# A four-layer graph network on one core: ends of attention runs joined in part inside the loop, codes compared from PSUM, unused matmuls on TensorE

**Profile.** The page is one execution under the profiler, slowest core; times in us unless marked ns, Lnnn a source line. Parts: engine busy times, 40 slices in busy tenths (PEclk is TensorE's granted clock), DMA queues, the critical chain, the costliest instruction groups (busy, mean ns, idle before and its releaser), DMA issues.

```text
span 4466.2 us, 55560 instructions
## 1 busy us (share of the span) xinstructions
PE 2621.6 (59%) x15225; PEld 2281.3 (51%) x15226; DVE 1916.1 (43%) x4693; ACT 332.3 (7%) x949; POOL 2680.5 (60%) x2751
## 2 busy tenths in 40 slices
PE   5587665476763666657744447733334666466654
PEld 3477664466662666643444444433334656455654
DVE  5554333333333343436555656422225443444335
ACT  0000000000000000013200003300000000000000
POOL 0567771777752777740377770277774777577770
PEclk7555555555555555558755557855555777566665
DMA  1122220322211222316722225611111111111110
GB/s 31 39 61 59 55 50 16 69 58 53 58 32 47 56 56 55 65 31 258 265 52 52 52 45 213 261 27 26 26 26 27 30 31 28 26 28 28 26 26 8
DMA packets 201415, 273.75 MB, mean 61 GB/s; under 512 B 116897, under 2 KB 118457, under 8 KB 188821
## 3 DMA queue, kind: packets, MB, share of 16 engines
q0 software_dynamic: 87552, 94.95, 12.8%
q1 hardware_dynamic: 113769, 177.57, 11.9%
HBM read 161.45 MB, written 110.86 MB: 61 GB/s over the span
## 4 chain that ended last, share of the span: by engine, by line
POOL 56%; issue 20%; PE 14%; DVE 7%; DMA 2%; POOLq 0%; ACT 0%; SPq 0%; DVEq 0%; ACTq 0%
POOL ring L620 32%; POOL ring L602 24%; PE ps L1070 6%; PE ps L887 1%; PE ps L816 1%; PE ps L993 1%; PE ps L928 1%; PE ps L806 1%; DVE onehot L1265 0%; DMA gat_nodes<-ends_table 0%; DVE arena L1378 0%; PE ps L851 0%; PE ps L960 0%; PE ps L930 0%; DMA gat_table<-gat_nodes 0%
## 5 line engine op out<-in xcount | busy, mean ns | idle before, releaser
L602 POOL DMA_INDIRECT ring<-gat_table,idx_now x1248 | 1195.9, 958 | 627.5 <-issue 379.1
L993 PE MATMUL ps<-ring,onehot 128*128 x3328 | 691.4, 395 | 975.2 <-DMA ring<-rel_table,idx_now 508.8
L993 PEld LDWEIGHTS ps<-ring,onehot 128*128 128x128 f32 x3328 | 656.9, 302 | 1015.7 <-issue 1015.7
L620 POOL DMA_INDIRECT ring<-rel_table,idx_now x782 | 748.2, 957 | 603.7 <-ACT idx_now L751 366.1
L928 PE MATMUL ps<-arena 128*128 128x80 f32 x2496 | 857.8, 447 | 75.3 <-issue 56.6
L620 POOL DMA_INDIRECT ring<-x_table,idx_now x694 | 703.5, 1014 | 292.8 <-issue 210.6
L928 PEld LDWEIGHTS ps<-arena 128*128 128x128 f32 x2496 | 680.9, 333 | 84.6 <-issue 84.6
L930 PEld LDWEIGHTS ps<-pick_ends,arena 128*88 128x88 f32 x2496 | 516.3, 267 | 0.0
L930 PE MATMUL ps<-pick_ends,arena 128*88 (+1 forms) x2496 | 467.1, 258 | 0.0
L1259 DVE TENSOR_SCALAR onehot<-iota,node_of,count 128x128 f32<-128x128 f32 x832 | 224.6, 371 | 402.0 <-PE ps L993 394.5
L1357 DVE TENSOR_REDUCE arena<-ps 128x128 f32<-128x384 f32 x156 | 86.9, 557 | 480.9 <-PE ps L910 480.9
(11 more groups left out here) (278 smaller groups left out, 2368.2 us busy)
## 6 DMA issues: line engine op xcount, KB each, us to landing
arena<-node_rows SPq DMA_DIRECT2D x208, 256.0 KB, 3.3
rel_table<-arena SPq DMA_DIRECT2D x48, 1056.0 KB, 4.0
rel_table<-arena SPq DMA_DIRECT2D x48, 1024.0 KB, 3.9
ring<-gat_table,idx_now POOLq DMA_INDIRECT x1248, 2.5
ring<-rel_table,idx_now POOLq DMA_INDIRECT x782, 2.5
ring<-x_table,idx_now POOLq DMA_INDIRECT x694, 2.5
arena<-in_L_gnn_W SPq DMA_DIRECT2D x4, 1040.0 KB, 8.8
gat_nodes<-ends_table SPq DMA_DIRECT2D x3, 1000.0 KB, 5.6
```

The lines of the kernel that those rows point to most:

```text
L602: pool.indirect_dma_start(out=ring[:, b, k, :], out_offset=None, in_=gat_table, in_offset=bass.IndirectOffsetOnAxis(ap=idx_now[:, 2 * b + ...
L620: pool.indirect_dma_start(out=rows[:, b * HALF + k, :], out_offset=None, in_=table, in_offset=bass.IndirectOffsetOnAxis(ap=idx_now[:, b, k ...
L993: ins = pe.matmul(flat[:, bass.ds(to[k], D)], onehot[:, q, k, :], rows_flat[:, bass.ds(row[k], D)], start=False, stop=False, skip_group_ch ...
```

**Old kernel.**

| | before |
|---|---|
| median of 3 runs | 4460.27 us (4452.44 to 4466.14) |
| the profiled execution's own time | 4468.04 us |
| its span in the profile | 4466.2 us |
| PE, PEld, DVE, ACT, POOL busy | 2621.6, 2281.3, 1916.1, 332.3, 2680.5 us |
| POOL's share of the chain that ended last | 56% |
| issues of gathers: attention, relational, mixed | 1248, 782, 694 |
| mean granted TensorE clock (share of full speed) | 0.575 |
| DVE comparison of a run's nodes, 128x2048 (line 1378), mean | 2284 ns |
| DVE copy of 128x512 f32 out of PSUM (line 1565), mean | 692 ns |
| DVE one-hot of 128x128 (lines 1257 and 1259), mean | 301 to 371 ns |

**Task.**

```python
def gat_layer(x, src, dst, W, a_src, a_dst, b):      # three of these, H = C = 8, self loops added
    h = (x @ W).reshape(N, H, C)
    e = leaky_relu((h * a_src).sum(-1)[src] + (h * a_dst).sum(-1)[dst], 0.2)
    m = segment_max(e, dst)
    ex = exp(e - m[dst])
    alpha = ex / (segment_sum(ex, dst)[dst] + 1e-16)
    return segment_sum(h[src] * alpha[:, :, None], dst).reshape(N, 64) + b
x = layernorm(x + gat(relu(gat(relu(gat(x))))))
# two relational layers: mean over the edges of one type (65 types) into a node, times that type's matrix
x = layernorm(x + relational(relational(x)))          # h -> relu(conv(h)) + relu(h @ res_W + res_b)
x = layernorm(x + (1 + eps) * x + segment_sum(x[src], dst))
agg = segment_sum(x[src] * edge_weight[:, None], dst)
z = relu(bn(relu(bn((agg + x) @ W1 + b1)) @ W2 + b2))
x = layernorm(x + z)
```

**Change tried.**

- Attention: the ends of the first 312 steps (EARLY) are joined inside the loop, in iterations 21 to 24, and only those of the last 104 after it. The gains of the early part are spread to 80 rows by ten DMAs from ScalarE, those of the late part by one matmul. The first three scatters wait for the early part alone.
- The comparison of a run's nodes moves ahead of the second sum of the looked-up values, and the transpose of the maxima waits for it.
- The node tables have a partition's 25 rows side by side, so that stores and the read-back are contiguous; the lists of sources are renumbered for it at the start.
- Bias and relu of the first two attention layers are applied by ScalarE as it copies the turned nodes of the next projection out of PSUM; the projection's input is made in two parts, of 12 and 13 tiles.
- Mixed rounds: ScalarE copies the codes of a group into a bank of PSUM, in f32, and VectorE compares from there.
- TensorE runs matmuls whose results are not used: 12 that add zeros ahead of the last sums of an attention layer, 40 of 512 columns ahead of the next projection, 16 ahead of the last four half-runs of every other round, 10 and 16 ahead of the two last projections.

The core of the diff:

```diff
+SCAN, COPY, ADD = 21, 22, 24
...
-        gains = gat_nodes[0:HEADS, TILES * (D + HEADS):TILES * (D + HEADS) + 4 * STEPS].rearrange("p (n s) -> p n s", n=4)
+        gains = gat_nodes[0:HEADS, at_gains].rearrange("p (n s) -> p n s", n=4)
+        row_gains = gat_nodes[0:MSG, at_gains].rearrange("p (n s) -> p n s", n=4)
+        run_end = small[0:HEADS].rearrange("p a n -> p (a n)")[:, 0:STEPS]
+        late_gains = ps[0:MSG, 5, 0:4 * ENDS].rearrange("p (n s) -> p n s", n=4)
+        late_turned = ps[0:ENDS, 6, 0:MSG]
+        codes_ps = ps[:, 7, 0:QUAD * P]
...
                 body(b, b, 0, True)
-            with eng.Fori(1, BLOCKS) as j:
+            with eng.Fori(1, BLOCKS - 1) as j:
                 with (before(j) if before else ExitStack()):
                         body(j * DEEP + b, b, j, False)
-            for b in range(2):
-                body(BLOCKS * DEEP + b, b, BLOCKS, False, b == 1)
+            for i in range((BLOCKS - 1) * DEEP, ITERS):
+                body(i, i % DEEP, i // DEEP, False, i == ITERS - 1)
...
                 r.table_ready.wait(sp, 1)
-                sp.dma_start(gat_table.rearrange("(t p) f -> p t f", p=P), ht).then_inc(r.table[0].sem, 16)
+                sp.dma_start(gat_table.rearrange("(p t) f -> p t f", t=TILES), ht).then_inc(r.table[0].sem, 16)
                 r.ends_written.wait(sp, 64)
-                sp.dma_start(u, ends_table[0:TILES * P, :].rearrange("(t p) c -> p t c", p=P)).then_inc(r.ends_back.sem, 16)
+                sp.dma_start(u, ends_table[0:TILES * P, :].rearrange("(p t) c -> p t c", t=TILES)).then_inc(r.ends_back.sem, 16)
...
                     pool.wait_ge(end_rows_out, 1)
-                r.ends_ready.wait(pool, 1)
                 for b in range(4):
+                    r.ends_ready.wait(pool, 2 if b == 3 else 1)
                     pool.indirect_dma_start(
...
-            def project(pj):
+            def project(pj, bias=None):
                 for g, (t, n) in enumerate(GROUPS):
-                    act.copy(xT[:, g % 2, 0:n, :], ps[0:D, 5 + g % 2, 0:n * P].rearrange("p (a n) -> p a n", n=P))\
-                       .then_inc(pj.xT.sem, 1)
+                    o, turned = xT[:, g % 2, 0:n, :], ps[0:D, 5 + g % 2, 0:n * P].rearrange("p (a n) -> p a n", n=P)
+                    if bias is None:
+                        act.copy(o, turned).then_inc(pj.xT.sem, 1)
+                    else:
+                        act.activation(o, turned, ACT.Relu, bias=bias).then_inc(pj.xT.sem, 1)
...
                     first = isinstance(i, int) and i == 0
+                    if isinstance(i, int) and i == COPY:
+                        spread_gains()
+                    if isinstance(i, int) and i == ADD:
+                        r.ends_T.wait(act, 1)
+                        act.copy(ends_out[:, 0:3, :], early_turned[:, :, HEADS:]).then_inc(r.ends_ready.sem, 1)
                     r.less_max.wait(act, i * 2 + 2)
+                def spread_gains():
+                    r.chained.wait(act, 1)
+                    act.activation(gains[:, :, 0:EARLY], gains[:, :, 0:EARLY], ACT.Exp).then_inc(r.gained.sem, 1)
+                    r.gained.wait(act, 1)
+                    for c in range(C):
+                        act.dma_start(row_gains[HEADS + c:HEADS + D:C, :, 0:EARLY], gains[:, :, 0:EARLY]).then_inc(r.gains_spread.sem, 16)
+                    for k in range(2):
+                        at = HEADS + D + k * HEADS
+                        act.dma_start(row_gains[at:at + HEADS, :, 0:EARLY], gains[:, :, 0:EARLY]).then_inc(r.gains_spread.sem, 16)
                 ends_kept(ITERS - 1)
-                r.chained.wait(act, 1)
-                act.activation(gains, gains, ACT.Exp).then_inc(r.gained.sem, 1)
-                r.ends_T.wait(act, 1)
-                act.copy(ends_out, ps[0:ENDS, 6, 0:4 * MSG].rearrange("p (b c) -> p b c", b=4)[:, :, HEADS:]).then_inc(r.ends_ready.sem, 1)
+                r.chained.wait(act, 2)
+                act.activation(gains[:, :, EARLY:], gains[:, :, EARLY:], ACT.Exp).then_inc(r.gained.sem, 1)
+                r.ends_T.wait(act, 2)
+                act.copy(ends_out[:, 3, :], late_turned[:, HEADS:]).then_inc(r.ends_ready.sem, 1)
                     act.copy(idx_now[:, b, :], idx[:, bass.ds(j * HALF, HALF)]).then_inc(r.staged.sem, 1)
-                for b in range(PARTS):
-                    load(b, b, b > LAG)
-                with act.Fori(1, LOADS // PARTS) as i:
+                def put_codes(g, a, loaded):
+                    r.codes_in[a].wait(act, loaded * 16)
+                    r.tile_hot.wait(act, g * TILES - TILES)
+                    act.copy(codes_ps, codes[:, a, :]).then_inc(r.codes_now.sem, 1)
+                def eight(i, last):
                     for b in range(PARTS):
-                        load(i * PARTS + b, b, True)
+                        n = b // QUAD
+                        if r.mixed and b % QUAD == QUAD - 1 and not last:
+                            put_codes(i * 2 + (n + 2), n % 2, i + (n + 1))
+                        load(i * PARTS + b, b, not (isinstance(i, int) and i == 0 and b <= LAG))
+                if r.mixed:
+                    put_codes(1, 1, 1)
+                eight(0, False)
+                with act.Fori(1, LOADS // PARTS - 1) as i:
+                    eight(i, False)
+                eight(LOADS // PARTS - 1, True)
                 load(LOADS - 1, 0, True)
...
                     t, n = GROUPS[g]
+                    if t == FIRST_TILES and pj.parts == 2:
+                        pj.inp.wait(pe, 2)
                     if g >= 2:
                     ins.then_inc(pj.mm.sem, 1)
+            busy_rhs = iota_k[:].rearrange("p n k -> p (n k)")[:, 0:4 * P]
+            def keep_busy(n, bank=7):
+                for _ in range(n):
+                    pe.matmul(ps[:, bank, :], ident_h[:], busy_rhs, start=True, stop=True, skip_group_check=True)
+            def add_nothing(n):
+                for _ in range(n):
+                    pe.matmul(ps[:, 0, 0:PERBANK * PITCH], ident_h[:], nothing[:, 0:1].broadcast_to([P, PERBANK * PITCH]),
+                              start=False, stop=False, skip_group_check=True)
                     r.scanned.wait(pe, i + 1)
+                    r.hot.wait(pe, i + 1)
                     pe.transpose(maxima_ps, seg_max, ident[:]).then_inc(r.maxima_T.sem, 1)
+                def turn_ends():
...
+                    r.joined.wait(pe, 1)
+                    for b in range(3):
+                        ins = pe.transpose(early_turned[:, b, :], joined[:, b * ENDS:(b + 1) * ENDS], ident[0:MSG, 0:MSG])
+                    ins.then_inc(r.ends_T.sem, 1)
+                    r.ends_ready.wait(pe, 1)
                             r.ends_kept.wait(pe, i)
+                        if isinstance(i, int) and i == ADD - 1:
+                            turn_ends()
                     for k in range(HALF):
                         turn_maxima(i)
+                        add_nothing(12)
                         return
-                r.gained.wait(pe, 1)
-                for n in range(3):
-                    ins = pe.matmul(ps[0:MSG, 5 + n, 0:STEPS], spread[:], gains[:, n, :], start=True, stop=True)
-                ins.then_inc(r.spread.sem, 1)
-                r.through.wait(pe, 1)
-                pe.matmul(ps[0:MSG, 5, 0:STEPS], spread[:], gains[:, 3, :], start=True, stop=True).then_inc(r.spread.sem, 1)
-                r.joined.wait(pe, 1)
-                for b in range(4):
-                    ins = pe.transpose(ps[0:ENDS, 6, b * MSG:(b + 1) * MSG], joined[:, b * ENDS:(b + 1) * ENDS], ident[0:MSG, 0:MSG])
-                ins.then_inc(r.ends_T.sem, 1)
+                r.gained.wait(pe, 2)
+                pe.matmul(late_gains, spread[:], gains[:, :, EARLY:], start=True, stop=True).then_inc(r.spread.sem, 1)
+                r.joined.wait(pe, 2)
+                pe.transpose(late_turned, joined[:, EARLY:], ident[0:MSG, 0:MSG]).then_inc(r.ends_T.sem, 1)
+                if r.layer < 2:
+                    keep_busy(40)
                         look(half + 1, (half + 1) % 2)
+                    if half == LOADS - 1:
+                        keep_busy(16)
                     add(half, half % 2, 0, 16 * HALF * (LOADS // PARTS) + 16 * SHORT if half == LOADS - 1 else None)
                 eight(LOADS // PARTS - 1, True)
+                keep_busy(16)
                 for half in range(LOADS - 1, HV):
...
             for l, pj in enumerate(bns):
+                keep_busy(16 if l else 10)
                 project(3 + l, pj, y, D)
...
             done(v.scalar_tensor_tensor(rel_of[:], tmp_s, -float(REL), rel_ps, ALU.mult, ALU.add))
-            done(v.tensor_copy(src_idx[:], src_ps))
+            then(v.tensor_copy(src_idx[:], src_ps))
+            then(v.tensor_scalar(count[:].bitcast(I32), src_idx[:], P - 1, None, ALU.bitwise_and))
+            then(v.scalar_tensor_tensor(tmp_s, count[:].bitcast(I32), float(TILES * P - 1), tmp_s, ALU.mult, ALU.add))
```

(139 more changed lines are left out.)

18 lines of the change are left out of this document (5 added, 13 removed).

**After the run.** The kernel now needs 3.1% less time.

The changed kernel took 4329.25 us (median, 4319.18 to 4329.59 us) against 4463.2 us (4452.44 to 4474.37 us) for the one before on the same chip: ratio 0.9694, 95% interval 0.9666 to 0.9723, or some 3.1% faster. The profiled executions span 4466.2 and 4317.4 us, 148.8 us apart.

| stretch | before | after | difference |
|---|---|---|---|
| start to the first gather | 123.3 | 116.1 | -7.2 |
| the three attention layers, to the first expansion matmul | 1916.2 | 1842.3 | -73.9 |
| the two relational layers, to the first gather of the mixed rounds | 1364.1 | 1359.3 | -4.8 |
| the two mixed rounds, to the landing of their last gather | 953.9 | 909.6 | -44.3 |
| last sums, two projections, norms | 108.7 | 90.1 | -18.6 |

The account below looks back on a forecast made before the run. POOL was taken to set the pace away from the stage ends, and one chain at an attention layer's end. The terms 35 + 74 + 12 + 5 - 3 = 123 us gave 4337 us, range 4295 to 4395.

Parts of the forecast that it names:

- The comparisons from PSUM free POOL: Mixed rounds: comparisons from PSUM slow to some 650 ns but leave POOL alone; 57 ns on 694 issues, 35 us taken.
- The end of an attention layer is one chain: Attention layers' ends: everything there is one chain; shortening it saves 21 us three times and 5.5 us twice, 74 in all.
- ends, to the start of the read-back: Attention layer's end: 104 columns left instead of 416 save 12 us, three of four scatters going early save 4.
- contiguous read-back and table store: Attention layer's end: the contiguous read-back and the table store together give about 4 us a layer.
- bias, relu, split: Attention layers' ends: bias, relu and the split save 5.5 us twice, 11 us.
- comparison off the chain of the last two steps, less turning and unused matmuls: Attention layer's end: the 2.3 us comparison leaves the chain, 3 us less; turning early ends and unused matmuls cost 2 back.
- last 32 sums: Attention layer's end: the forecast put 0 on these sums.
- The clock at the ends of the other rounds and in the projections: Last sums of four rounds: sixteen unused matmuls raise the clock for part, 3 us each, 12; projections some 5.
- Setup: Start of the kernel: added setup costs 3 us.
- The strongest case against: Mixed rounds: comparisons from PSUM take 1.5 us, VectorE sets the pace, 264 us against 88 saved, 4636 us; slower 0.03.

**Why the prediction held in its total, and where its steps missed.**

The kernel is 134 us faster for three main reasons: most of the joining of the ends moved from behind the loop into it, comparisons that read from PSUM no longer hold back POOL's issues, and the unused matmuls raise TensorE's clock for the last sums and the two last projections. In the traces the attention layers are 73.9 us shorter, the mixed rounds 44.3 and the part behind the last gather 18.6. Each of the three was undone alone:

| part put back | time lost, timed | by the traces | in the forecast |
|---|---|---|---|
| early ends joined after the loop | 50 us | 61 us | 48 (3 x 16), less a share of the 2 a layer for turning them and for unused matmuls |
| codes compared in bf16 from SBUF | 38 us | 45 us | 35 |
| no unused matmuls | 22 us | 35 us | 17, less the other share of those 2 a layer |

The first row is more than the move won over the kernel before: put back, the two parts are joined one behind the other, which takes 30.6 us in layer 2 where the one join of the kernel before took 25.2. Against that kernel the chains show 15.5 us a layer. If the parts are added all the same, the timed ones leave some 26 us (0.0306 - 0.0085 - 0.0050 - 0.0112 = 0.0059 of 4463), and those of the traces next to nothing. The layout of the tables, the move of bias and relu, the split of the projection's input and the moved comparison were not run by themselves. What the chains show of the layout and of bias, relu and the split is in the table below, 2.1 us a layer and 5.6 us in each of two.

**The comparisons from PSUM free POOL: right.** The step was that POOL paces the mixed rounds, that VectorE's comparisons from SBUF to SBUF lengthen its issues, and that slower comparisons from PSUM would cost nothing. They took 738 ns instead of the 650 I estimated, and it did not matter: VectorE was busy for 277 of the 436 us of the first mixed round and for 299 of the 436 us of the second. The mean issue fell from 1014 to 955 ns. With the codes in bf16 in SBUF it was 1019 ns and the kernel 38 us slower, and with f32 codes in SBUF 1154 ns and 124 us slower, although the comparison itself then took only 476 ns. The loss lies in single issues that wait for a run of back-to-back comparisons: of the 62 runs that overlap an issue, 27 held one beyond 1.15 us in the kernel before, all 62 with f32 codes in SBUF, and 2 with the codes in PSUM. Of the 27 issues held in the kernel before, 13 ended 0.12 us after the run did, with a length of 2.27 us in one of them, and 10 ended 0.82 us after it. The Trainium skill names a cause in "SBUF — State Buffer", in the section "SBUF: two separate sides": while VectorE runs an operation in a mode that uses two ports, GpSimd is locked out and cannot write its DMA descriptors. The Trainium skill's "VectorE: DVE Perf Modes", in the section on the 2×_2P mode, says that this mode needs SBUF, since PSUM has one read port. The traces agree with both as to the source of the operand: 1154 ns and 1019 ns from SBUF, 955 ns from PSUM. They name neither the mode of an instruction nor what POOL was writing, and 35 of the 62 runs from SBUF in the kernel before held back no issue; that part stays open.

**The end of an attention layer is one chain: right in the sum, wrong in its terms.** The forecast was 21 us a layer and 5.5 more in the first two, 74 in all, and the stretch is 73.9 us shorter. In layer 2, by the chains:

| term | forecast | traces |
|---|---|---|
| ends, to the start of the read-back | 12 + 4 | 25.2 to 9.7 us: 15.5 (joins 19.1 to 7.4, scatters 6.2 to 2.3) |
| contiguous read-back and table store | 4 | 5.63 to 4.70 and 5.78 to 4.65 us: 2.1 |
| bias, relu, split | 5.5 | landing of the read-back to the projection, 14.9 to 9.2 us: 5.6 |
| comparison off the chain of the last two steps, less turning and unused matmuls | 3 - 2 = 1 | 2 lost (27.2 us of the whole layer less the other terms) |
| last 32 sums | 0 | 12.2 to 6.2 us: 5.9 |

The steps that missed are those of the last two rows and of the read-back and store. I let the comparison of 2.2 us leave the chain of both last steps; in the last iteration it stayed there, because the transpose of the maxima was made to wait for it. I took the 12 unused matmuls for a pure cost. They overran (4.44 us on the chain), but the clock rose during them and the 32 pairs of sums behind them ran in 6.2 us instead of 12.2. Without any unused matmuls each layer was 4.0 to 4.2 us longer. And the store and read-back, which I took 4 us off, gave 2.1. That the total of 74 came out was luck: the clock gave 5.9 us a layer that I had at nothing, and the comparison with the unused matmuls and the read-back with the store fell short by 3 and 2 us.

**The clock at the ends of the other rounds and in the projections: right in kind, mis-sized in both.** I took 3 us from the last sums of each of the four rounds behind the attention layers, 12 us. It is nothing measurable in the first relational round, where the sums still wait for one-hots and look-ups, and 2 to 4 us in the other three. The clock did not hold through all of them: in the six traces with unused matmuls the last 64 sums of the program took 10.5 to 11.9 us, for 13.9 us in both traces without. I took some 5 us for the projections. The two last ones went from 18.6 and 18.4 us to 11.1 and 10.7 us, 15 us in all, in the profiled execution. In two more traces, with the same unused matmuls ahead of these two, the clock fell back in the middle of the last one, which took 15.6 and 15.7 us, so that there the two gain some 10 us. The two of the attention layers gained nothing: 18.7 us with 40 unused matmuls ahead of each and 18.7 us without. The 40 ended 6.5 us before the projection began, and the granted clock was 0.50 again when it did. With 64 of them the gap was 1.2 us, the clock 1.00, and the projection took 11.1 us.

**Setup: the cost does not show.** I took a cost of 3 us for the renumbering, and the profiled execution was 7.2 us ahead at the first gather, 116.1 for 123.3 us. Most of that is the clock: in it the first projection ran at the upper level (groups of 8 at 1.04 us). With the same instructions up to there, in the kernel without the 40 unused matmuls, it ran at the lower one (1.92 us), as in the kernel before, and the first gather came at 122.5 us; in the kernel without any unused matmuls it came at 123.5 us. Against the 123.3 us of the kernel before, that leaves within 1 us for the renumbering. No unused matmul stands ahead of this projection, so an execution may get either level. Some 7 of the 149 us between the two profiles are of that kind. The profiled execution was also 10 us faster than the other three of the same kernel, and the medians, 134 us apart, are the better measure.

The strongest case against, that VectorE would pace the mixed rounds with comparisons of 1.5 us, did not come near: at 738 ns VectorE was idle for over 30% of both mixed rounds.

**What to carry to other kernels.**

Where POOL's indirect DMAs pace a stage, price VectorE's work by what it does to POOL's issues and not by its own length: here the kernel with comparisons of 738 ns from PSUM was 38 us faster than with those of 366 ns from SBUF. Work behind a loop that another engine paces is worth moving into the loop as soon as its inputs are there (15.5 us a layer here). A term that leaves the chain must be followed to the waits that its new place creates. Unused matmuls paid here when they lasted until 1.2 us before the real work (11.1 against 18.7 us for a projection) and gave nothing with a gap of 6.5 us.

**What the runs showed of the hardware.**

- The same comparison of 128x512 to bf16 took 366 ns on bf16 in SBUF, 476 ns on f32 in SBUF and 738 ns on f32 in PSUM, and the mean issue of an indirect DMA beside them was 1014, 1154 and 955 ns. Reading f32 codes from SBUF cost the kernel 124 us and reading bf16 codes from there 38 us, while VectorE was busy with them for 224 and 162 us: the harm goes with the number of runs that catch an issue (all of 62, and 28 of 62) more than with the time that they take.
- The granted clock stayed at 0.50 (1.2 GHz) through blocks of 12 and 14 us of f32 sums without a gap. It rose to 1.00 (2.4 GHz) while the 12 unused bf16 matmuls ran (4.4 us), and in the changed kernel's layer 2 it was still there for the 6 us of f32 sums and, with 64 unused ones, for the 11 us of an f32 projection behind them. It did not always last: with the early ends joined after the loop it fell back to 0.50 within the same sums, which took 8.3 us, and it fell back within the last 16 of the 64 sums at the end of the program, although TensorE ran them without a gap.
- The same instructions can get either level. The first projection ran at 1.2 GHz in one trace and at 2.4 GHz in another, and the table's first store came 6.5 us apart (117.0 and 110.5 us). The last projection took 10.7 us in one trace and 15.6 us in another.
